# Order of VectorE's expert adds: chunk by chunk instead of expert by expert

### What is the reference?

```python
probs = jax.nn.softmax(logits.astype(jnp.float32), axis=-1)
rw, sel = jax.lax.top_k(probs, TOP_K)                       # TOP_K = 2 of E = 8
combine = jnp.sum(jax.nn.one_hot(sel, E) * rw[..., None], axis=1)
eo  = jnp.einsum('nl,eld->end', xf, expert_w) + expert_b[:, None, :]
mod = gam[:, None, None] * eo + bet[:, None, :]
out = jnp.einsum('ne,end->nd', combine, mod)                # h = h + out
```

### What was edited?

VectorE does expert 0 of chunk 0, then (after the mask's match operations) experts 1 to 3 of chunk 0, then experts 0 to 3 of chunk 1. Before, it alternated between the chunks at every expert. Each add waits for the one before it through `c_stt`, since both use the same accumulator; before, the one awaited lay two adds back. The product L794 of chunk 0 waits for the first four adds of the batch before, that of chunk 1 for all eight; before, it was seven and eight.

```diff
@@ TensorE, phase_c
                     for c in range(C):
-                        wait(pe, c_stt, E * b - 1 + c)
+                        wait(pe, c_stt, E * b - E // 2 + c * E // 2)
                         mm(bank[3 + 2 * c][0:P, :], C_xT[(r - 4) % 4][:, c * P:(c + 1) * P],
@@ VectorE, phase_c
-                    for e in range(1):
-                        for c in range(C):
-                            dve.wait_ge(c_E, 4 * b + c + 1)
-                            v.scalar_tensor_tensor(out=acc[:, c, :], in0=bank[3 + 2 * c][0:P, e * D:(e + 1) * D],
-                                                   scalar=C_c[s][:, c, e:e + 1],
-                                                   in1=C_h[(r - 4) % 4][:, c, :],
-                                                   op0=ALU.mult, op1=ALU.add).then_inc(c_stt, 1)
+                    dve.wait_ge(c_E, 4 * b + 1)
+                    v.scalar_tensor_tensor(out=acc[:, 0, :], in0=bank[3][0:P, 0:D], scalar=C_c[s][:, 0, 0:1],
+                                           in1=C_h[(r - 4) % 4][:, 0, :], op0=ALU.mult, op1=ALU.add).then_inc(c_stt, 1)
...
-                    for e in range(1, E // 2):
-                        for c in range(C):
-                            dve.wait_ge(c_stt, E * b + 2 * e + c - 1)
+                    for c in range(C):
+                        for e in range(1 - c, E // 2):
+                            if e == 0:
+                                dve.wait_ge(c_E, 4 * b + c + 1)
+                            else:
+                                dve.wait_ge(c_stt, E * b + c * E // 2 + e)
                             v.scalar_tensor_tensor(out=acc[:, c, :], in0=bank[3 + 2 * c][0:P, e * D:(e + 1) * D],
-                                                   scalar=C_c[s][:, c, e:e + 1], in1=acc[:, c, :],
+                                                   scalar=C_c[s][:, c, e:e + 1],
+                                                   in1=C_h[(r - 4) % 4][:, c, :] if e == 0 else acc[:, c, :],
                                                    op0=ALU.mult, op1=ALU.add).then_inc(c_stt, 1)
```

### Where does the old version spend its time?

How to read it: one execution, slowest core, us unless ns; L and a number is a source line. 1 busy time by engine, 2 the same in 40 slices (tenths; PEclk the granted TensorE clock), 3 DMA queues, 4 the chain that set the end, 5 groups by cost and what they waited for, 6 DMA issues and landing times.

```text
span 1629.8 us, 39772 instructions
## 1 busy us (share of the span) xinstructions
PE 1483.6 (91%) x9233; PEld 1226.2 (75%) x9233; DVE 1410.5 (87%) x5617; ACT 953.0 (58%) x2562; POOL 1095.1 (67%) x2068
## 2 busy tenths in 40 slices
PE   5999999999999998999999997888847999999996
PEld 4999999999878885555555556777735888888886
DVE  4999999999889995999999997999976899888875
ACT  0656556556577774766766666777723444444442
POOL 2776776776678883777777777777731566766677
PEclk8999999999999997999999999999967999999998
DMA  3310110110000000000000000000001122211111
GB/s 92 90 31 28 31 30 28 32 30 28 10 1 0 0 0 1 1 0 0 0 0 0 0 0 2 0 0 0 0 5 71 58 64 64 65 65 64 63 40 32
DMA packets 58440, 41.83 MB, mean 26 GB/s; under 512 B 3938, under 2 KB 57867, under 8 KB 58380
## 3 DMA queue, kind: packets, MB, share of 16 engines
q1 hardware_dynamic: 57304, 40.76, 8.2%
q10 hardware_dynamic: 1076, 0.37, 0.1%
HBM read 32.90 MB, written 8.22 MB: 25 GB/s over the span
## 4 chain that ended last, share of the span: by engine, by line
PE 66%; DVE 17%; issue 7%; ACT 4%; POOL 3%; DMA 1%; DVEq 1%; ACTq 0%; POOLq 0%; SPq 0%
PE bank L661 7%; PE bank L693 7%; PE bank L921 6%; PE bank L929 6%; PE bank L794 4%; PE bank L943 4%; PE bank L679 4%; PE bank L956 4%; PE bank L683 3%; PE bank L703 3%; PE bank L746 3%; ACT narrow L1087 3%; PE bank L801 2%; DVE wvo L1494 2%; DVE wide L1277 2%
## 5 line engine op out<-in xcount | busy, mean ns | idle before, releaser
L598 POOL TENSOR_SCALAR E_PT<-tokenrow,narrow 128x248 fp32r<-128x248 f32 x256 | 239.9, 954 | 7.9 <-POOL narrow L595 4.0
L1163 ACT ACTIVATE narrow<-bank,cols 128x244 f32<-128x244 f32 x256 | 105.0, 462 | 184.2 <-PE bank L921 183.9
L1087 ACT ACTIVATE narrow<-bank,narrow 124x128 f32<-124x128 f32 x512 | 146.3, 374 | 110.5 <-PE bank L801 110.5
L794 PE MATMUL bank<-wx,narrow 128*124 128x512 f32 x256 | 127.9, 622 | 26.8 <-DVE wvo L1494 26.8
L693 PEld LDWEIGHTS bank<-wide 128*124 128x124 f32 x1024 | 121.5, 187 | 34.1 <-issue 29.3
L519 POOL TENSOR_TENSOR wide<-wide,narrow 124x512 f32<-124x512 f32 x128 | 130.3, 1039 | 9.8 <-DVE narrow L1319 9.8
L661 PE MATMUL bank<-wide 128*124 128x128 f32 x1024 | 124.3, 275 | 4.6 <-DVE wx L1254 4.6
L921 PE MATMUL bank<-wide,w 128*128 128x244 f32 x512 | 127.2, 372 | 0.7 <-ACT wide L1179 0.7
L693 PE MATMUL bank<-wide 128*124 128x128 f32 x1024 | 122.4, 273 | 4.3 <-ACT wide L1000 4.3
L661 PEld LDWEIGHTS bank<-wide 128*124 128x124 f32 x1024 | 118.3, 189 | 6.1 <-DVE wx L1254 5.5
L801 PE MATMUL bank<-wx,narrow 128*124 128x512 f32 x256 | 121.3, 596 | 0.0
(11 more groups left out here) (242 smaller groups left out, 4538.0 us busy)
## 6 DMA issues: line engine op xcount, KB each, us to landing
narrow<-idxrows SPq DMA_DIRECT2D x64, 236.4 KB
wide<-in_x_dram SPq DMA_DIRECT2D x64, 64.0 KB
wide<-in_x_dram SPq DMA_DIRECT2D x64, 62.0 KB
out_dram<-h SPq DMA_DIRECT2D x64, 62.0 KB
wide<-in_x_dram SPq DMA_DIRECT2D x64, 61.5 KB
out_dram<-h SPq DMA_DIRECT2D x64, 61.5 KB
w<-in_L_ffn_W_dram SPq DMA_DIRECT2D x1, 1024.0 KB
wide<-in_L_ffn_beta_w_dram SPq DMA_DIRECT2D x1, 512.0 KB
```

What stands on the lines that cost most here:

```text
L598: nc.gpsimd.tensor_scalar(E_PT[(r - 9) % 2][:, k, :], tokenrow[:, :], col[:, k:k + 1], None, ALU.is_equal).then_inc(e_PT, 1)
L794: mm(bank[3 + 2 * c][0:P, :], C_xT[(r - 4) % 4][:, c * P:(c + 1) * P], wx[:, 0:E // 2, :].rearrange("p e d -> p (e d)"), start=True, stop= ...
L1087: last = fn(C_t[:, c, e, :], bank[4 + 2 * c][0:P, e * D:(e + 1) * D], ACT.Copy, scale=C_c[s][:, c, E // 2 + e:E // 2 + e + 1])
L1163: fn(E_hm[k][:, f, :], bank[3 + k][:, f * Q4 * K:(f + 1) * Q4 * K], ACT.Gelu, bias=b1col[:, e0 + k, f:f + 1], scale=1.0).then_inc(e_hm, 1)
```

### What were the times without the change?

| | |
|---|---|
| time, median of 3 runs (lowest to highest) | 1631.01 us (1630.93 to 1633.08) |
| profiled execution: its own time / its span | 1631.56 us / 1629.8 us |
| TensorE busy, share of the span | 1483.6 us (91%) |
| VectorE busy | 1410.5 us (87%) |
| GpSimd busy | 1095.1 us (67%) |
| ScalarE busy | 953.0 us (58%) |
| the eight adds per batch, L1494 and L1476: first and last start | 640.1 and 991.7 us |
| TensorE idle before L794 until a VectorE add ended, whole run | 26.8 us |

### What happened to the run time?

New time over old: 1.0017, so close to no change.

| | before | after |
|---|---|---|
| time, median of 20 runs each (us) | 1631.9 (1630.05 to 1633.85) | 1634.68 (1631.25 to 1636.75) |
| profiled execution: own time / span (us) | 1631.56 / 1629.8 | 1634.62 / 1632.8 |
| VectorE busy (us) | 1410.5 | 1416.1 |

The ratio is 1.0017, with a 95% interval of 1.0011 to 1.0024: the kernel became slower by about 2.8 us.

What follows compares the result with a forecast made beforehand. It took no single engine as full in the dense-expert stage, but a loop over two batches (10.9 us) through TensorE, ScalarE, GpSimd and VectorE. Terms: -4 + 8 = about +4 us, forecast 1635 us, 1626 to 1650 in 8 of 10 cases.

Steps and rivals of the forecast that it cites:

- the loop over two batches: Dense-expert stage: product, ScalarE's scaling, GpSimd's add, VectorE's mask operation and adds, next product; 10.9 us per two batches.
- the dependence: VectorE's adds: five per batch now directly follow their own input, at 0.115 us each, 0.58 us more per batch.
- VectorE's own loop: VectorE fills up with the longer adds; its loop over two batches comes to about 10.9 us.
- The term of -4 us: Second product starts after about 3.06 us instead of 3.19, worth 0.13 us per two batches, about 4 us in all.
- The term of +6 to +11 us: Mask operation runs into GpSimd's second add, up to 0.7 us lost in a quarter to half of the batch pairs.
- the sum of +4 us: Whole kernel: -4 us from the second product plus 8 us from the held mask operation; slower given 0.47.

### Why the kernel became 2.8 us slower, and where the prediction stood

The main cause: with the chunk-by-chunk order five of a batch's eight adds read the output of the add just before them. A chained add follows after 0.39 us, an independent one after 0.26 us, and the eight adds took 3.05 us instead of 2.41 us, 0.64 us more per batch. This is shown by taking away the dependence alone, with order and release kept and two partial sums per chunk (never joined, so that two experts are left out): 1614.41 us, 20 us less than with it. GpSimd, which holds three small operations of VectorE (they take longer while it adds), is not the price: they were held 0.80 us per batch before the change, 0.42 us after it, and 0.75 us in the faster kernel with two partial sums. The early start of the first product, which the new order allows, is worth about 10 us: with the new order and the old release the kernel took 1644.5 us, 13.5 us more than before, although TensorE's stop of 0.30 us between the two products is gone there; so that stop is not the price either. Most of the 0.64 us was paid by time that VectorE had stood anyway, 0.43 us per batch held in the mask operation while GpSimd added, and 0.18 us waiting for ScalarE. What is left is 0.02 us per batch in the steady part, 0.9 us over 40 batches, and 2.2 us that had arisen by the 14th batch.

Point by point:

- That the loop over two batches, from product through ScalarE and GpSimd to VectorE's mask operation and adds, sets the time before the change: right. With GpSimd's first add cut from 1.27 to about 0.73 us (which leaves two experts out) the old order fell by 19.6 us, 0.33 us per batch. The mask operation took 0.24 us less per batch, thus 0.48 us over the loop's two batches, nearly the whole cut. A second operation of VectorE that GpSimd holds, the subtraction L1460 ahead of the softmax, which the prediction did not name, took 0.12 us less; the two together make up the gain.
- That the dependence costs 0.58 us of VectorE time per batch: right in kind, 0.64 us measured.
- That VectorE's own loop grows to about 10.9 us for two batches, what the old loop took: right, 11.04 us measured against 11.00 us for the old loop, and it is the reason for the small outcome. The change put VectorE in the place of the old loop at nearly the same length: its wait for ScalarE, 8.2 us from 700 to 920 us before, is at most 1.2 us after. With GpSimd's first add cut, the new order still took 5.506 us per batch against 5.519 us, where the old one fell from 5.498 to 5.167 us.
- The term of -4 us, 0.13 us per two batches because the second product starts a little sooner: this step failed. The second product did start about 3.1 us after the first add, as predicted, but a gain on the old loop is worth next to nothing once VectorE's loop is longer: the shortened GpSimd add, which is a gain on the old loop too, moved the changed kernel's batch by 0.013 us.
- The term of +6 to +11 us, the mask operation caught by GpSimd's second add in a quarter to a half of the pairs of batches: mis-sized. In the steady part the mask operation was never held longer than 0.22 us beyond its 0.15 us. The weights operation behind it was caught in 9 of the 40 batches from 700 to 920 us, for about 0.5 us each, and this is already part of the 5.519 us. In the first batches the mask operation was caught, for 0.6 us at 684 us, and 2.2 of the 3.1 us of distance had arisen there. That these holds made them is not shown: over the first 13 batches the three small operations were held 6.8 us in all, against 9.9 us before the change.
- So that the sum of +4 us stood near the measured +2.8 us is luck in part: the two terms that it is made of, of opposite sign, were both too large. What was right is what stands behind them, that VectorE's longer adds just fill the time of the old loop.

What stays open: what the 2.2 us of the first batches are made of was not tried. In the profiled executions the distance was 3.1 us at 930 us and 3.0 us at the end, but in between it was smaller: 1.5 us where the last join of the stage began (995.5 before, 997.0 after). A stretch at the lower granted clock lies ahead of that join before the change and behind it after the change. The columns of interest in these windows are the bounds and, third from the end, the granted clock; before:

```profile
980.00:990.00 10.00, 8.58 (x25) 4.10 (x24) 6.35 (x28) 4.29 (x14) 5.49 (x10) 0.83 0.01 2
```

and after:

```profile
1000.00:1010.00 10.00, 9.28 (x56) 8.30 (x57) 7.49 (x45) 6.61 (x17) 7.31 (x23) 0.83 0.00 0
```

The mean of 0.83 is a mixture of the two levels, 2.4 and 1.2 GHz, and each kernel has one such window there. Whether the change moved it was not tested.

### What carries over to other kernels?

Two accumulations that alternate hide each other's latency; doing them one after the other frees the first input sooner but exposes the latency at every add that follows its own input, here five of eight at 0.13 us each. To have both, keep independent adds next to each other, for instance with two partial sums, and count in the join. Before pricing extra work on an engine, ask how long it stands held or waiting in the same batch: here 0.64 us of extra time per batch cost 2.8 us in all, and the same extra time cost 17.4 us in all once the hold was made shorter.

### What did the runs show of the hardware?

The small mask operation on VectorE, 124 x 16 elements with both inputs in SBUF, took 0.15 us alone and up to 1.03 us beside a GpSimd add; it shows as a longer operation, not as idle time. The larger adds, which read one input from PSUM, were not held: all 384 adds for experts 1 to 3 took 0.330 to 0.346 us in the kernel before, and in the changed kernel three chained ones took 1.12 us at 805.16 us, during GpSimd's L553 (805.38 to 806.65 us), as they did without it at 803.75 us (1.11 us).

A GpSimd add that is shortened may only let the next one hold the same operation: with L553 cut to 0.73 us, the mask operation of the changed kernel took 0.39 us in the mean, against 0.23 us with the full add.

Adds of 124 x 128 elements on VectorE started every 0.26 us when each waited for the add two back, and every 0.39 us when it waited for the one directly before.
